# Moving the last projection pair's elementwise steps ahead of the first attention steps, and the constants into the first stage

**Trace summary.** How to read it: one execution, slowest core, us unless ns; L and a number is a source line. 1 busy time by engine, 2 the same in 40 slices (tenths; PEclk the granted TensorE clock), 3 DMA queues, 4 the chain that set the end, 5 groups by cost and what they waited for, 6 DMA issues and landing times. The chain is left out here.

```text
span 2504.2 us, 35283 instructions
## 1 busy us (share of the span) xinstructions
PE 2403.2 (96%) x13050; PEld 1921.0 (77%) x13065; DVE 1621.0 (65%) x2673; ACT 1188.3 (47%) x2287; POOL 885.3 (35%) x930
## 2 busy tenths in 40 slices
PE   7999999999999999999999799999899999999797
PEld 6888888887888878888888678888678787878443
DVE  4433333337898898988988586444355656565797
ACT  3111111117999999999999521110142323131398
POOL 0121221214666666666666321111011101010497
PEclk9999999999999999999999899999889999999899
DMA  6333333343444444444543544433202212212365
GB/s 225 128 118 128 125 126 112 107 138 112 118 114 110 110 118 111 116 108 107 127 104 91 171 178 156 160 135 135 101 30 80 89 72 81 79 59 76 122 239 202
DMA packets 236297, 301.67 MB, mean 120 GB/s; under 512 B 15456, under 2 KB 156768, under 8 KB 236128
## 3 DMA queue, kind: packets, MB, share of 16 engines
q1 hardware_dynamic: 236128, 299.43, 37.6%
HBM read 165.15 MB, written 117.44 MB: 113 GB/s over the span
## 5 line engine op out<-in xcount | busy, mean ns | idle before, releaser
L837 POOL TENSOR_SCALAR prob<-prob,factor 128x640 f32<-128x640 f32 (+7 forms) x512 | 377.7, 751 | 287.1 <-DVE factor L811 286.8
L805 DVE TENSOR_REDUCE neg_max<-ps_s 128x1 f32<-128x640 f32 (+7 forms) x512 | 386.1, 754 | 91.2 <-PE ps_s L730 84.9
L777 ACT ACTIVATE prob<-ps_s,neg_max 128x640 f32<-128x640 f32 (+7 forms) x512 | 382.2, 747 | 60.1 <-DVE neg_max L805 54.2
L815 DVE TENSOR_TENSOR pT_lo<-ps_t,pT_hi 128x512 fp32r<-128x512 f32 x576 | 382.0, 679 | 4.2 <-ACT pT_hi L784 3.5
L727 PE MATMUL ps_s<-kT,qT 128*128 128x512 f32 (+2 forms) x1536 | 382.1, 359 | 0.8
L784 ACT ACTIVATE pT_hi<-ps_t 128x512 fp32r<-128x512 f32 x576 | 336.9, 601 | 15.0 <-PE ps_t L741 10.7
L727 PEld LDWEIGHTS ps_s<-kT,qT 128*128 128x128 f32 x1536 | 269.2, 189 | 60.8 <-issue 10.8
L741 PE MATMUL ps_t<-ident_r,prob_words 128*128 128x128 f32 x2304 | 270.3, 248 | 6.1 <-DVE pT_lo L815 2.7
L756 PE MATMUL ps_o<-pT_hi,v_sb 128*128 128x512 f32 x576 | 260.1, 452 | 1.2 <-ACT y_both L789 0.9
L741 PEld LDWEIGHTS ps_t<-ident_r,prob_words 128*128 128x128 f32 x2304 | 230.8, 141 | 26.3 <-DVE pT_lo L815 3.5
L345 PE MATMUL ps_w<-xT_hi,w_qkv_hi 128*128 128x512 f32 x768 | 244.0, 399 | 0.7 <-DVE w_qkv_lo L484 0.7
(11 more groups left out here) (167 smaller groups left out, 4000.2 us busy)
## 6 DMA issues: line engine op xcount, KB each, us to landing
qT_all<-split SPq DMA_DIRECT2D x128, 256.0 KB, 2.5
qT<-qT_all SPq DMA_DIRECT2D x128, 256.0 KB, 3.1
x_in<-x SPq DMA_DIRECT2D x64, 512.0 KB, 3.4
x_in<-in_x SPq DMA_DIRECT2D x64, 256.0 KB, 3.8
kT<-kT_all SPq DMA_DIRECT2D x32, 512.0 KB, 6.7
y_low<-y_both SPq DMA_DIRECT2D x128, 128.0 KB, 2.2
yT<-y_sb SPq DMA_DIRECT2D x128, 128.0 KB, 2.9
x_res<-in_x SPq DMA_DIRECT2D x32, 512.0 KB, 3.4
```

The lines of the kernel that those rows point to most:

```text
L777: nc.scalar.activation(probabilities(prob, n), ps_s[n % S_RING][:, 0:width(n)].rearrange("p (j k) -> p j k", k=P), ACT.Exp, bias=neg_max[: ...
L805: nc.vector.tensor_reduce(neg_max[:, n % ROWS:n % ROWS + 1], ps_s[n % S_RING][:, 0:width(n)], axis=AX.X, op=ALU.max, negate=True).then_inc ...
L815: nc.vector.tensor_tensor(pT_lo[:, k % PT, :], ps_t[k % T_RING][:], pT_hi[:, k % PT, :].bitcast(F32), ALU.subtract)\
L837: nc.gpsimd.tensor_scalar(row, row, factor[:, n % ROWS:n % ROWS + 1], 1.0, ALU.mult, ALU.mult).then_inc(p_normed, 1)
```

**Starting point.**

| what | value |
|---|---|
| median of the timed runs | 2506.59 us |
| the profiled execution's own time; its span | 2506.3 us; 2504.2 us |
| PE matmul busy, share of the span | 2403.2 us, 96% |
| VectorE, ScalarE, GpSimd busy | 1621.0 us, 1188.3 us, 885.3 us |
| stretch 560 to 577 us: PE busy, VectorE busy, granted clock | 16.95 of 17 us, 9.37 us, 1.00 |
| stretch 577 to 583 us: the same | 3.87 of 6 us, 5.37 us, 1.00 |
| stretch 583 to 594 us: the same | 8.46 of 11 us, 6.33 us, 0.69 |
| stretch 594 to 611 us: the same | 16.89 of 17 us, 15.20 us, 1.00 |

**Task.**

```python
q = (x @ Wq).reshape(b, t, H, DH)
k = (x @ Wk).reshape(b, t, HKV, DH)
v = (x @ Wv).reshape(b, t, HKV, DH)
q = _apply_rope(q, sin, cos, half)   # x1*cos - x2*sin, x1*sin + x2*cos
k = _apply_rope(k, sin, cos, half)
att = jnp.einsum('bthgd,bshd->bhgts', qg, k) / np.float32(np.sqrt(DH))
att = jax.nn.softmax(where(causal, att, -inf))
y = jnp.einsum('bhgts,bshd->bthgd', att, v).reshape(b, t, d)
```

**Modification.** The block of the constants goes away: its steps stand at the head of GpSimd's and VectorE's part of the first large block, and a new semaphore lets TensorE wait for the copied identities ahead of its first transposes. In the attention the last pair's products move from ahead of maximum 9 to ahead of maximum 8, and its rotation from behind scaling 7 to behind scaling 3. Nothing is added to or left out of the arithmetic.

```diff
-def make_constants(nc, K):
-    with ExitStack() as ctx:
-        block = ctx.enter_context(nc.Block())
...
+def make_constants(nc, block, K):
+    @block.gpsimd
+    def _(pool):
...
+    @block.vector
+    def _(dve):
+        dve.wait_ge(K.selected, 1)
+        nc.vector.tensor_copy(K.ident_r[:], K.ident[:])
+        nc.vector.tensor_copy(K.ident_h[:], K.ident[:]).then_inc(K.copied, 1)
...
+            pe.wait_ge(K.copied, 1)
             for k in range(4):
                 transpose_x(0, k)
...
                 if kind == "M":
-                    if n == 9:
+                    if n == 8:
                         projection.evacuate(dve, BESIDE)
                     maximum(n)
...
                     scale(n)
-                    if n + 1 == 2 * GROUP:
+                    if n + 1 == GROUP:
                         projection.rotate(pool, BESIDE)
...
-        make_constants(nc, K)
...
             with nc.Block() as block:
+                make_constants(nc, block, K)
```

More of the change, by code:

```diff
@@ L57, in __init__ @@
         self.selected = ctx.enter_context(nc.semaphore("selected"))
+        self.copied = ctx.enter_context(nc.semaphore("copied"))
         self.pool_passed = ctx.enter_context(nc.semaphore("pool_passed"))
@@ L156, in load_cross @@
             sp.dma_start(self.context[:, t, :], ctx_in[t * P:(t + 1) * P, :]).then_inc(self.context_loaded[t], 16)
-def make_constants(nc, K):
-    with ExitStack() as ctx:
-        block = ctx.enter_context(nc.Block())
[L163 to L179, removed]
+def make_constants(nc, block, K):
+    @block.gpsimd
+    def _(pool):
+        nc.gpsimd.memset(K.minus_half[:], -0.5)
+        nc.gpsimd.memset(K.ident[:], 0.0)
+        nc.gpsimd.memset(K.mask[:], 0.0).then_inc(K.filled, 1)
+        pool.wait_ge(K.filled, 1)
+        nc.gpsimd.affine_select(out=K.ident[:], in_=K.ident[:], compare_op=ALU.not_equal, fill=1.0, base=0,
+                                pattern=[[-1, P]], channel_multiplier=1)
+        nc.gpsimd.affine_select(out=K.mask[:], in_=K.mask[:], compare_op=ALU.is_ge, fill=MASKED, base=0,
+                                pattern=[[-1, P]], channel_multiplier=1).then_inc(K.selected, 1)
+    @block.vector
[3 more added lines that the diff above has]
+        nc.vector.tensor_copy(K.ident_h[:], K.ident[:]).then_inc(K.copied, 1)
 ProjectionEnd = collections.namedtuple("ProjectionEnd", "number pairs project evacuate rotate split_high split_low store "
-                                       "projected evacuated lo_ready stores")
+                                   "projected evacuated lo_ready stores")
 def project_qkv(nc, block, K, staging, semaphores, x, w_qkv, rope_cos, rope_sin, qT_out, kT_out, v_out):
```

**Outcome.** Run time stayed within half a per cent, down by 0.27%.

With the change the kernel took a median of 2498.68 us (2497.43 to 2499.74, 7 runs) against 2506.59 us before. The ratio is 0.9973, 95% interval 0.9963 to 0.9983: 6.8 us by the ratio, 4.3 to 9.3 us by its interval; the two medians lie 7.9 us apart, which this interval includes. The profiled span went from 2504.2 to 2496.6 us.

A forecast was written before the change was run, and what follows sets the result against it. The prediction took TensorE to set the time at the start and the handover. Its terms, 2.05 (start) + 2.5 (rotation) + 0.85 (clock) = 5.4 us gained, gave 2501.2 us, range 2498.8 to 2503.8.

The forecast's parts named there:

- TensorE sets the time in both places: Start and handover: TensorE is busy nearly throughout otherwise, so time it loses at the start and between 577 and 594 us is lost for good.
- The constants' block costs 2.05 us ahead of the first load: Start: without the block the first loads leave near 0.75 instead of 2.81 us, shifting everything behind by about 2.05 us.
- The products in VectorE's idle time only move the first wait of the handover: Handover: products end near 579.2 instead of 581.2 us, but TensorE's first idle mostly stays, as the next score awaits exponential 8.
- The rotation behind the fourth scaling of probabilities instead of the eighth takes the second wait away: Handover: an earlier rotation spares ScalarE's 3.54 us idle and TensorE's 2.54 us wait; gain 2.3 to 3.1 us, summed as 2.5.
- The clock gives back up to 1 us: Handover: TensorE's clock, granted at 0.69 between 583 and 594 us, recovers sooner without the second gap; summed as 0.85 us.
- The strongest way to the other side: Handover: maximum 8 delayed by 1.5 us delays the next scores, TensorE idles longer, the low clock lasts; time near 2508 us.

**Why the prediction was right in the main, and which of its terms were too small.**

The prediction was 5.4 us gained, 2501.2 us, with a range down to 2498.8 us. Measured were 2498.68 us, just below that range, and 6.8 us by the ratio (4.3 to 9.3 us). The times alone thus do not show the sum too small; the pair of traces does, with 3.82 us gained by the end of the projection and 4.54 us at the handover, 8.4 us where 5.4 us were forecast. The main cause of the outcome is the handover from the projection to the attention, where the elementwise steps of the last projection pair (products with cos and sin on VectorE, a rotation on GpSimd, a split on ScalarE and VectorE) run among the attention's first steps: with both moves alone the kernel took 2500.35 us beside 2504.76 us, a ratio of 0.9983 and 4.3 us. Inside it the main cause is the rotation's place in GpSimd's strict order: with that one line alone moved, 2501.83 us beside 2505.36 us, again 4.3 us by the ratio. The rest came from the start: with the constants alone moved, 2502.39 us beside 2505.36 us, 2.5 us by the ratio, between 0 and 4.8 us.

- **TensorE sets the time in both places: right.** VectorE, ScalarE and GpSimd kept their busy times, and most of what TensorE saved early stayed: its last score matmul of the attention came 8.4 us sooner (1396.1 to 1387.7 us), its last matmul of all 7.2 us sooner (2492.5 to 2485.3 us). No run shows the cause of the 1.2 us between the two. In traces of the other kernels that difference goes either way, from 0.9 us given back (the loads held back) to 0.7 us more gained (one constant in a block ahead).
- **The constants' block costs 2.05 us ahead of the first load: right in the part that was summed, too small for the start.** The loads left at 0.72 instead of 2.81 us, 2.09 us sooner. Holding them back to 2.57 us in the changed kernel made the last pair end 2.17 us later in the trace, and the time 1.8 us longer by the ratios, which is within their noise. But in the pair of traces the lead at the end of the projection was 3.8 us. In the trace of before the first loads took 7.82 us to TensorE's first work, the longest of eight traces; after it took 6.51 us, the shortest. That is 1.31 us of the 3.8 us, and the rest, about 0.4 us, comes with fewer matmuls at the slow pace TensorE starts with (the lead grew from 3.42 to 3.89 us between the rows of the projection at 18.04 and 20.80 us before, 14.62 and 16.91 us after). The prediction took the landing as fixed. Whether the missing block shortens it is not settled: 6.83 to 7.82 us in five traces with a block ahead of the loads, 6.51 to 6.83 us in three without. Four of the five share the very same start and took 7.82, 7.04, 7.10 and 6.83 us, so up to 1 us of the lead may be the luck of this pair.
- **The products in VectorE's idle time only move the first wait of the handover, that of TensorE for VectorE's products: right.** With the products alone moved, the wait of 2.0 us ahead of the third transpose became one of 1.59 us ahead of the next score, for an exponential on ScalarE, and the time did not change (ratio 0.9998, 0.9989 to 1.0007).
- **The rotation behind the fourth scaling of probabilities instead of the eighth takes the second wait away: right, at the size forecast.** In its old place ScalarE stood 3.54 us for it with the copies of two transposes queued behind, and TensorE 2.54 us for those. With the rotation alone moved, the waits were 0.59 us on ScalarE and none on TensorE. TensorE's idle time over the stretch from the last pair to the first maximum of 768 columns fell from 4.72 to 2.28 us, and to 1.88 us with the whole change: 2.84 us, where 2.5 us were forecast.
- **The clock gives back up to 1 us: mis-sized, 1.70 us where the sum held 0.85 us.** This is the step of the handover that failed. The prediction read the mean clock of 0.69 between 583 and 594 us as one slow stretch that would end sooner. The trace of before has two, one behind each wait: 583.20 to 586.90 us at a mean clock of 0.54, some 2 us behind the end of the first wait of 2.03 us, and 589.88 to 593.75 us at 0.56, right behind the second of 2.54 us. Between them a 128x512 matmul ran at full pace (0.40 us at 586.94 us). After the change the first is as it was (a row of four score matmuls takes 1.86 us at 579.56 us, as against 1.83 us at 583.36 us before), full pace is back at 582.65 us, and with the second wait the whole second stretch is gone. Its cost, 3.87 us at 0.56, is 3.87 x 0.44 = 1.7 us, an estimate that meets what was measured: the same 85 matmuls were busy 15.74 us at a granted clock of 0.83 before and 14.04 us at 0.89 after. With the constants alone or the products alone moved, both waits and both slow stretches are there, the second 3.05 us long at 0.50 and 3.45 us at 0.51; with the rotation alone moved, the second wait and the second stretch are both gone (clock 1.00 from 586.51 us on).

A slow stretch is TensorE at the lower of its two levels, 1.2 instead of 2.4 GHz: where the granted clock is 0.50 (591 to 593 us before), 128x512 matmuls in a row start 0.43 us apart, and 0.22 us apart where it is 1.00 (from 582.65 us after).

The Trainium skill (TensorE: Matmul & The Clock Gate, What's actually happening) puts it that "the default state is throttled, and activity releases the throttle". The trace agrees as far as the release goes: in the kernel after, TensorE ran its slow matmuls from 579.56 us on without a wait and was at full pace by 582.65 us.

The strongest way to the other side was that a maximum delayed by 1.5 us would lengthen TensorE's idle time ahead of the next scores. The maximum did come 1.52 us later, counted from the last pair's last matmuls (3.07 instead of 1.55 us), and the scores waited for it, but the third transpose had gained more: TensorE's wait there went from 2.03 to 1.59 us.

**What to carry to other kernels.**

When work of the last tile of one stage is slotted into the fixed orders of the next, follow the whole chain (here VectorE, GpSimd, ScalarE, VectorE) and ask at each link how long the result is ready before the engine reaches its slot. Moving the first link alone changed nothing, since GpSimd still took up the rotation 4.8 us after the products ended (583.29 against 577.81 + 0.68 us), while moving the second link alone, with the first unmoved, brought most of the gain. Count a wait of TensorE together with the slow matmuls behind it: in all eight traces each of the handover's waits (1.59 to 2.85 us) was followed by a slow stretch of its own, and the wait of 2.54 us that went took about 1.7 us of slow matmuls with it. A mean clock over a stretch can hide this, so look at the single matmuls. And let the first loads leave before setup that nobody needs until they land, here 2.09 us sooner.

**What the runs showed of the hardware.**

The length of a slow stretch differs between runs with the same wait ahead of it. With one constant made in a block ahead of the loads, TensorE idled 1.79 us over the stretch from the last pair to the first maximum of 768 columns, with the whole change 1.88 us, and the wait ahead of the score was 1.59 us in both. But the low level then held for about 6.8 us (an estimate from a mean clock of 0.58 over 8.07 us) instead of 3.4 us (0.66 over 5.06 us): 15.49 us busy against 14.04 us for the same 85 matmuls. So the 1.70 us that the clock gave back here is not to be had in every run, and beside the 20.46 us of before the handover is worth 3.2 to 4.6 us by the traces.

The first loads, the same requests from the same queue in all eight kernels, took between 6.51 and 7.82 us to TensorE's first work. Four of these kernels have the same instructions up to that point, and they alone differ by 0.99 us. So a single pair of traces does not show that a difference of about 1 us at the start comes from the change.
